# Edge network kernel on eight cores: products of x with 128 rows in place of 65

## The chip, the cores and the metric

The kernel runs on the eight cores of one Trainium2 chip. Each core takes 8 of the 64 graphs, and no core waits for another. The metric is the device time of the slowest core, in microseconds (us): 246.73 us is the median of three runs of the kernel before.

## The reference, cut to what matters

```python
# x: (64, 128, 64)   adj: (64, 128, 128)   hidden size 128, everything in float32
e_in = concat([x_i broadcast, x_j broadcast])           # (b, j, i, 128)
node2edge = relu(e_in @ W_e1 + b_e1)
edge2edge = relu(node2edge @ W_e2 + b_e2)
out = einsum('bij,bijh->bjh', adj, edge2edge)
out = relu(out @ W_n1 + b_n1)
out = relu(out @ W_n2 + b_n2)
out = concat([x, out]) @ W_out + b_out
x = layernorm(x + out)
```

The first layer splits into two products of x, `v = W_e1[64:]^T x` and `u = W_e1[:64]^T x + b_e1`, so that an edge (j, i) has `relu(v_i + u_j)`. The bias is a 65th row of the weights, against a row of ones under x. So every product of x sums over 65 rows: 64 features and the ones.

## The kernel before

Hidden units lie on the 128 partitions. The work is cut in tiles of 8 values of j (8 x 128 = 1024 edges), 16 tiles per graph, 128 tiles per core; two tiles are a pair. For each pair GpSimd (POOL) adds v and u into a slot of `y_ring` (L307, 128x2048), ScalarE (ACT) makes the relu in place (L344), and TensorE (PE) multiplies by `W_e2` in four halves of 512 columns (L585) into `z_ps`. VectorE (DVE) takes each half with max and the product with the adjacency, summing over i (L481); for the even ones of some couples of j it leaves the product in `prod`, and ACT sums those (L354). POOL subtracts the sums that were made together (L291). Per group of graphs the node layers run on PE between tiles (L615, L619, L623), then the output product (L595 for x, L632 for the hidden part) and the layer norm. SyncE (SP) issues all DMAs in one queue.

Each engine has its order of instructions written out by hand, and the engines run ahead of each other as far as the rings allow: `y_ring` has 5 slots, `z_ps` 3 tiles, `prod` 4 tiles.

What the change touches:

- `first_pack` (65 partitions, 384 columns) holds the two weights `w_v`, `w_u` and the first graph's x. `first_products` (L537 to L540) multiplies them at the start of the program: `early_v` and `early_u` for VectorE, then `first_ps`, which ACT copies to `first_vu` (L403). POOL's first L307 waits for that copy (`first_saved`).
- Ahead of them `keep_busy(WARM)` runs 12 bf16 products of a constant of ones, 128 rows by 256 columns (L637), with results that nobody reads, and one more behind them. Then come tile 0 in pieces of 256 columns (L582) and the rest in pieces of 512 (L585).
- `x_sb` (65 partitions, 8 graphs, 128) holds x for the other graphs. `vu_products` (L552) multiplies it in four parts behind tiles 8, 29, 52 and 84; `out_x_product` (L595) uses it with `w_out_x` from `out_sb`, to which POOL adds the identity once (L312, behind pair 15) and which ACT then centres (L374, L378).
- DVE and POOL have almost nothing to do before the first products: three memsets on DVE (L441 to L443), and on POOL only the four constants of the prologue.

A float32 product is two records in the trace, and so is each of its weight loads (PEld).

Of the kernel before, what the change touches and what calls it, by code (L numbers as in the profile page):

```python
# [29 lines left out]
DMA = 16  # L30
# [15 lines left out]
def build_gnn(nc, x_ones, adj_t, adj_rows, adj_n, adj_first, pack, edge_pack, node_pack, out_pack, out):  # L46
    K, B, N = x_ones.shape
    F = K - 1
    H = edge_pack.shape[0]
    TILES = N // TJ  # L50
    PAIRS = TILES // 2
    ALL = TILES * B
# [5 lines left out]
    with ExitStack() as ctx:  # L58
        def sb(name, shape, dt=F32):
            return ctx.enter_context(nc.sbuf_tensor(name, shape, dt))  # L60
# [4 lines left out]
        def sem(name):  # L65
            return ctx.enter_context(nc.semaphore(name))

        first_pack = sb("first_pack", [K, 2 * H + N])
        w_v, w_u = first_pack[:, 0:H], first_pack[:, H:2 * H]
        first_x = first_pack[:, 2 * H:2 * H + N]  # L70
        edge_sb = sb("edge_sb", [H, H + 1])
# [2 lines left out]
        w_n1, w_n2 = node_sb[:, 0:H], node_sb[:, H:2 * H]  # L74
        w_out_h = node_sb[:, 2 * H:2 * H + F]
        b_n1, b_n2 = node_sb[:, 2 * H + F:2 * H + F + 1], node_sb[:, 2 * H + F + 1:2 * H + F + 2]
        out_sb = sb("out_sb", [K, 2 * F])
        w_out_x, eye = out_sb[:, 0:F], out_sb[:, F:2 * F]
        neg_b_e2 = sb("neg_b_e2", [H, 1])
        mean_x = sb("mean_x", [K, 1])  # L80
        mean_h = sb("mean_h", [H, 1])
        spare_x = sb("spare_x", [K, F])
        spare_h = sb("spare_h", [H, F])

        x_sb = sb("x_sb", [K, B, N])
        adj_nat = sb("adj_nat", [N, B, N])
        adj_wide = sb("adj_wide", [H, A_RING, CHUNK, TJ, N])
        first_vu = sb("first_vu", [H, 2, N])
# [15 lines left out]
        root_in = sb("root_in", [N, 1])  # L104
# [17 lines left out]
        x0_in = sem("x0_in")  # L122
# [2 lines left out]
        eps_set = sem("eps_set")  # L125
        tile_in = [sem(f"tile_in_{t}") for t in range(FIRST_TILES)]
        adj_in = [sem(f"adj_in_{s}") for s in range(A_RING)]
        early_done = sem("early_done")
        vu_done = sem("vu_done")
        first_saved = sem("first_saved")  # L130
# [97 lines left out]
        @block.sync  # L228
        def _(sp):
            def first_tile(t):  # L230
                dst = adj_wide[:, t // CHUNK, t % CHUNK].rearrange("p j i -> p (j i)")
                sp.dma_start(dst, adj_first[t]).then_inc(tile_in[t], DMA)

            def x_part(part):
                some = slice(*PARTS[part])
                sp.dma_start(x_sb[:, some], x_ones[:, some]).then_inc(x_in[part], DMA)

            def nat_part(g):
                some = slice(GROUPS[g][0], GROUPS[g][-1] + 1)
                sp.dma_start(adj_nat[:, some], adj_n[:, some]).then_inc(adj_nat_in[g], DMA)  # L240

            def adj_chunk(c):
                if c >= A_RING:
                    sp.wait_ge(z_free, freed((c - A_RING) * CHUNK + CHUNK - 1, 1))
                b, q = divmod(c, TILES // CHUNK)
                if c < ROW_CHUNKS:
                    src = adj_rows[c - FIRST_TILES // CHUNK]
                else:
                    src = adj_t[b, q * CHUNK * TJ:(q + 1) * CHUNK * TJ, :].rearrange("j i -> (j i)").partition_broadcast(H)
                sp.dma_start(adj_wide[:, c % A_RING].rearrange("p t j i -> p (t j i)"), src  # L250
                             ).then_inc(adj_in[c % A_RING], DMA)

            def store(g):
                first, size = GROUPS[g][0], len(GROUPS[g])
                sp.wait_ge(norm_step, NORM * (g + 1))
                sp.dma_start(out[first:first + size].rearrange("b n f -> n b f"), y_out[:, g % 2, 0:size, :]
                             ).then_inc(stored[g % 2], DMA)

            sp.dma_start(first_pack[:], pack).then_inc(first_pack_in, DMA)
            sp.dma_start(edge_sb[:], edge_pack).then_inc(edge_pack_in, DMA)  # L260
            for t in range(FIRST_TILES):
                first_tile(t)
                if t == 5:
                    x_part(0)
            for c in range(FIRST_TILES // CHUNK, CHUNKS):
                adj_chunk(c)
                if c in X_CHUNK:
                    x_part(X_CHUNK.index(c) + 1)
                if c in NAT_CHUNK:
                    nat_part(NAT_CHUNK.index(c))  # L270
                if c == X0_CHUNK:
                    sp.dma_start(x_sb[:, 0:1], x_ones[:, 0:1]).then_inc(x0_in, DMA)
                if c == PACK_CHUNK:
                    sp.dma_start(node_sb[:], node_pack).then_inc(node_pack_in, DMA)
                    sp.dma_start(out_sb[:], out_pack).then_inc(out_pack_in, DMA)
                if c == 40:
                    store(0)
                if c == 56:
                    store(1)
            for g in range(2, LAST + 1):  # L280
                store(g)
            sp.wait_ge(stored[0], DMA * (LAST // 2 + 1))
            sp.wait_ge(stored[1], DMA * ((LAST + 1) // 2))

        @block.gpsimd
        def _(pool):
            def rest(b):
                pool.wait_ge(first_saved_of, b + 1)
                for piece in pieces(b):
                    first, second = of_couples(agg[:, b, :], piece, 0), of_couples(agg[:, b, :], piece, 1)  # L290
                    ins = nc.gpsimd.tensor_tensor(second, second, first, ALU.subtract)  # L291
                ins.then_inc(rest_set, 1)

            for pair in range(FIRST_Y // 2, PAIRS * B):
                b, p = divmod(pair, PAIRS)
                if pair == FIRST_Y // 2:
                    pool.wait_ge(first_saved, 1)
                if b and p == 0:
                    pool.wait_ge(vu_saved, (b + 1) // 2)
                if pair >= Y_RING:  # L300
                    pool.wait_ge(z_ready, 4 * (pair - Y_RING + 1))
                lo, at = max(0, FIRST_Y - 2 * pair) * TJ, p * 2 * TJ
                y = y_ring[:, pair % Y_RING, lo:, :]
                shape = [H, 2 * TJ - lo, N]
                each_v = v_of(b).unsqueeze(1).broadcast_to(shape)
                each_u = u_of(b)[:, at + lo:at + 2 * TJ].unsqueeze(2).broadcast_to(shape)
                nc.gpsimd.tensor_tensor(y, each_v, each_u, ALU.add).then_inc(y_sum, 1)  # L307
                if b and p == POOL_REST:
                    rest(b - 1)
                if pair == ADD_EYE:  # L310
                    pool.wait_ge(out_pack_in, DMA)
                    nc.gpsimd.tensor_tensor(w_out_x, w_out_x, eye, ALU.add).then_inc(eye_added, 1)  # L312
            rest(B - 1)
            pool.wait_ge(first_summed, ALL)
            pool.wait_ge(z_free, freed(ALL - 1, 0))
            piece = (TILES - END, TILES, END_COUPLES)
            first, second = of_couples(agg[:, B - 1, :], piece, 0), of_couples(agg[:, B - 1, :], piece, 1)
            nc.gpsimd.tensor_tensor(second, second, first, ALU.subtract).then_inc(rest_set, 1)
# [119 lines left out]

        @block.vector
        def _(dve):  # L440
            nc.vector.memset(zeros[:], 0.0).then_inc(zeros_set, 1)  # L441
            nc.vector.memset(root_in[:], 1.0).then_inc(root_in_set, 1)
            nc.vector.memset(four_eps[:], 4.0 * LN_EPS).then_inc(eps_set, 1)  # L443

            dve.wait_ge(early_done, 1)
# [88 lines left out]
        def _(pe):  # L534
            def first_products():
                pe.wait_ge(first_pack_in, DMA)
                nc.tensor.matmul(early_v, w_v, first_x, start=True, stop=True)  # L537
                nc.tensor.matmul(early_u, w_u, first_x[:, 0:DVE_EARLY], start=True, stop=True).then_inc(early_done, 1)  # L538
                nc.tensor.matmul(first_ps[:, 0:N], w_v, first_x, start=True, stop=True)  # L539
                nc.tensor.matmul(first_ps[:, N:2 * N], w_u, first_x, start=True, stop=True).then_inc(vu_done, 1)  # L540

            def vu_products(part):
                lo, hi = PARTS[part]
                pe.wait_ge(x_in[part], DMA)
                if part == 0:
                    pe.wait_ge(first_saved, 1)
                if part == 1:
                    pe.wait_ge(rows_saved, 1)
                if part > 1:
                    pe.wait_ge(norm_step, NORM * (part - 1))  # L550
                for side, w in enumerate((w_v, w_u)):
                    ins = nc.tensor.matmul(node_bank[:, side * 2 * N:(side * 2 + hi - lo) * N], w,  # L552
                                           flat(x_sb[:, lo:hi]), start=True, stop=True)
                ins.then_inc(vu_done, 1)
# [155 lines left out]
```

## Time and profile before

| | us |
|---|---|
| median of 3 runs | 246.73 (246.72 to 246.85) |
| the profiled execution, its own time | 247.05 |
| span of the slowest core in it (core 1) | 245.3 |
| spans of the eight cores | 243.3 to 245.3 |
| PE busy on core 1 | 239.5 (98%) |
| DVE, ACT, POOL busy on core 1 | 234.2, 233.6, 223.9 |

The span runs from a core's first to its last instruction; the time of an execution is 1.75 us longer. Four engines are over 90% busy, so busy shares alone say little on which one sets the end. The views used below are the spans core by core, the instructions of the first microseconds on several cores, and the chain of work that ended last, which can be followed on any core, not only the slowest.

### The profile page before, as it was taken

What the parts mean: (1) busy time and instruction counts of PE and PEld (TensorE: products, weight loads), DVE (VectorE), ACT (ScalarE), POOL (GpSimd) and SP (SyncE); (2) the same over time, 40 slices, a digit from 0 to 9 for tenths busy, and PEclk for the clock granted to TensorE, in tenths of its full rate; (3) what the DMA queues carried; (4) which work ended last, traced back from release to release, by engine and by line L of the source; (5) the groups of instructions that cost most, each with busy time, mean ns of one, the idle gap of its engine ahead of it and who ended that gap; (6) DMA issues with size and microseconds to landing.
All of it is one profiled execution on the core that took longest, in us unless ns stands there. A gap on an engine that the chain in (4) does not pass through costs nothing.

```text
span 245.3 us, 3895 instructions; the slowest of 8 cores (243.3 to 245.3 us)
## 1 busy us (share of the span) xinstructions
PE 239.5 (98%) x619; PEld 115.1 (47%) x619; DVE 234.2 (95%) x1310; ACT 233.6 (95%) x917; POOL 223.9 (91%) x77
## 2 busy tenths in 40 slices
PE   8999999999999999999999999999999999999982
PEld 7545444445445454544444445444444545444452
DVE  3999999999999989999999998999999999999992
ACT  3989999999999999999999998999999999999992
POOL 1999999999999999999999999999999999999300
PEclk9999999999999999999999999999999999999997
DMA  5999999999999999999999999999999999981000
GB/s 112 317 304 322 357 337 330 336 347 321 328 343 338 353 306 331 307 314 256 344 333 288 272 320 313 325 301 288 281 335 297 304 274 314 281 332 41 3 0 11
DMA packets 12763, 68.78 MB, mean 280 GB/s; under 512 B 2427, under 2 KB 3778, under 8 KB 5314
## 3 DMA queue, kind: packets, MB, share of 16 engines
q1 hardware_dynamic: 12738, 68.53, 87.9%
q14 instruction: 20, 0.16, 0.3%
q8 instruction: 5, 0.08, 0.1%
HBM read 68.26 MB, written 0.26 MB: 279 GB/s over the span
## 4 chain that ended last, share of the span: by engine, by line
PE 96%; DVE 2%; ACT 0%; issue 0%; DVEq 0%; ACTq 0%
PE z_ps L585 88%; PE z_ps L582 1%; PE node_bank L552 1%; PE z_ps L637 1%; DVE z_ps L481 1%; DVE prod L481 1%; PE node_bank L619 1%; PE node_bank L615 1%; PE node_bank L632 1%; PE node_bank L623 1%; PE node_bank L595 0%; PE node_bank L539 0%; DVE y_out L516 0%; PE act_bank L623 0%; PE act_bank L619 0%
## 5 line engine op out<-in xcount | busy, mean ns | idle before, releaser
L585 PE MATMUL z_ps<-y_ring,edge_sb 128*128 128x512 f32 x506 | 220.7, 594 | 0.0
L307 POOL TENSOR_TENSOR y_ring<-vu 128x2048 f32<-128x2048 f32 x56 | 200.2, 3609 | 0.0
L481 DVE SCALAR_TENSOR_TENSOR prod<-z_ps,neg_b_e,adj_wide 128x256 f32<-128x256 f32 x392 | 167.9, 477 | 2.5 <-issue 2.0
L585 PEld LDWEIGHTS z_ps<-y_ring,edge_sb 128*128 128x128 f32 x506 | 96.1, 191 | 114.5 <-issue 98.3
L344 ACT ACTIVATE y_ring<-y_ring 128x2048 f32<-128x2048 f32 x62 | 122.3, 1972 | 1.1 <-POOL y_ring L307 0.7
L354 ACT ACTIVATE prod<-prod 128x128 f32<-128x128 f32 x392 | 109.2, 386 | 1.0 <-DVE prod L481 0.2
L354 ACT ACTIVATION_READ_ACCUMULATOR prod<-prod 128x1 f32 x392 | 83.8, 247 | 0.0
L481 DVE SCALAR_TENSOR_TENSOR z_ps<-z_ps,neg_b_e,adj_wide 128x128 f32<-128x128 f32 x240 | 74.5, 351 | 0.0
L481 DVE DVE_READ_ACCUMULATOR z_ps<-z_ps,neg_b_e,adj_wide 128x1 f32 x240 | 33.0, 138 | 0.0
L481 DVE DVE_READ_ACCUMULATOR prod<-z_ps,neg_b_e,adj_wide 128x1 f32 x392 | 31.2, 80 | 0.0
L307 POOL TENSOR_TENSOR y_ring<-first_vu 128x2048 f32<-128x2048 f32 x6 | 21.4, 3608 | 5.3 <-ACT first_vu L403 5.3
L291 POOL TENSOR_TENSOR agg<-agg 128x48 f32<-128x48 f32 (+2 forms) x9 | 2.3, 260 | 8.8 <-ACT agg L360 8.8
L327 ACT ACTIVATE y_ring<-first_vu 128x128 f32<-128x128 f32 x16 | 4.8, 387 | 0.0
L450 DVE TENSOR_SCALAR y_ring<-act_bank 128x128 f32<-128x128 f32 x6 | 1.7, 347 | 3.2 <-PE act_bank L538 3.2
L384 ACT ACTIVATE node<-node_bank,node_sb 128x256 f32<-128x256 f32 (+1 forms) x8 | 3.9, 488 | 0.0
L637 PE MATMUL z_ps<-const-bfloat16-1.0 128*128 128x256 bf16 x13 | 3.1, 417 | 0.8 <-PEq L703 0.8
L552 PEld LDWEIGHTS node_bank<-x_sb,first_pack 65*128 65x128 f32 x16 | 2.9, 190 | 2.1 <-issue 1.9
L552 PE MATMUL node_bank<-x_sb,first_pack 65*128 65x256 f32 (+1 forms) x16 | 3.7, 352 | 0.0
L582 PE MATMUL z_ps<-y_ring,edge_sb 128*128 128x256 f32 x8 | 3.6, 634 | 0.0
L403 ACT ACTIVATE first_vu<-node_bank 128x256 f32<-128x256 f32 x1 | 0.4, 385 | 3.0 <-PE node_bank L540 3.0
L595 PEld LDWEIGHTS node_bank<-out_sb,x_sb 65*128 65x128 f32 x14 | 2.4, 191 | 1.4 <-issue 1.4
L493 DVE TENSOR_SCALAR var<-total 128x1 f32<-128x1 f32 x8 | 0.9, 148 | 2.1 <-ACT squares L394 2.1
(72 smaller groups left out, 55.9 us busy)
## 6 DMA issues: line engine op xcount, KB each, us to landing
adj_wide<-adj_t SPq DMA_DIRECT2D x40, 1024.0 KB, 30.9
adj_wide<-adj_rows SPq DMA_DIRECT2D x18, 1024.0 KB, 27.2
adj_wide<-adj_first SPq DMA_DIRECT2D x12, 512.0 KB, 12.0
adj_nat<-adj_n SPq DMA_DIRECT2D x3, 128.0 KB, 30.8
x_sb<-x_ones SPq DMA_DIRECT2D x3, 65.0 KB
out<-y_out SPq DMA_DIRECT2D x3, 64.0 KB, 30.1
node_sb<-node_pack SPq DMA_DIRECT2D x1, 161.0 KB, 24.4
adj_nat<-adj_n SPq DMA_DIRECT2D x2, 64.0 KB, 28.3
```

Source lines behind the costliest of these rows:

```text
L307: nc.gpsimd.tensor_tensor(y, each_v, each_u, ALU.add).then_inc(y_sum, 1)
L327: ins = nc.scalar.activation(first_y_of(j), first_vu[:, 0, :], ACT.Relu, bias=first_vu[:, 1, j:j + 1])
L344: nc.scalar.activation(slot, slot, ACT.Relu).then_inc(y_ready, 1)
L354: ins = nc.scalar.activation(p, p, ACT.Copy, accum_out=to)
L384: nc.scalar.activation(dst[:, 0:cols], node_ps(g)[:, 0:cols], ACT.Relu, bias=bias).then_inc(node_act, 1)
L481: ins = nc.vector.scalar_tensor_tensor(out=prod[:, tile % P_RING, n:last + 1, :] if paired(tile, n) else e, in0=e, scalar=neg_b_e2[:], in1 ...
L552: ins = nc.tensor.matmul(node_bank[:, side * 2 * N:(side * 2 + hi - lo) * N], w, flat(x_sb[:, lo:hi]), start=True, stop=True)
L582: ins = nc.tensor.matmul(rows(z[:, n:n + 2]), w_e2, rows(y[:, n:n + 2]), start=True, stop=True)
L585: nc.tensor.matmul(rows(z), w_e2, rows(y), start=True, stop=True).then_inc(z_ready, 1)
L615: nc.tensor.matmul(node_ps(g)[:, 0:cols], b_rows[:], flat(adj_nat[:, first:first + size]), start=True, stop=False)
L619: nc.tensor.matmul(node_ps(g)[:, 0:cols], w_n1, flat(agg[:, first:first + size]), start=False, stop=True).then_inc(node_mm, 1)
L637: nc.tensor.matmul(rows(z_ps[:, 0, 0:2, :]), ones[:, 0:H], ones, start=True, stop=True)
```

## The change

Every tile that holds rows of x or of its weights (`first_pack`, `x_sb`, `out_sb`, and the small `mean_x` and `spare_x`) gets 128 partitions in place of 65. The 65 rows of data go to partitions 63 to 127, and partitions 0 to 62 are set to zero on the chip: of `first_pack` by a memset on DVE, the first instruction there, and of `x_sb` and `out_sb` by two memsets on POOL. The products name the whole tiles and so have 128 rows. The numbers computed are the same.

```diff
+    BLANK = H - K
-        first_pack = sb("first_pack", [K, 2 * H + N])
+        first_pack = sb("first_pack", [H, 2 * H + N])
-        out_sb = sb("out_sb", [K, 2 * F])
+        out_sb = sb("out_sb", [H, 2 * F])
-        x_sb = sb("x_sb", [K, B, N])
+        x_sb = sb("x_sb", [H, B, N])
...
-                sp.dma_start(x_sb[:, some], x_ones[:, some]).then_inc(x_in[part], DMA)
+                sp.dma_start(x_sb[BLANK:, some], x_ones[:, some]).then_inc(x_in[part], DMA)
-            sp.dma_start(first_pack[:], pack).then_inc(first_pack_in, DMA)
+            sp.dma_start(first_pack[BLANK:], pack).then_inc(first_pack_in, DMA)
-                    sp.dma_start(out_sb[:], out_pack).then_inc(out_pack_in, DMA)
+                    sp.dma_start(out_sb[BLANK:], out_pack).then_inc(out_pack_in, DMA)
...
+            nc.gpsimd.memset(x_sb[0:BLANK], 0.0).then_inc(x_blank_set, 1)
+            nc.gpsimd.memset(out_sb[0:BLANK], 0.0).then_inc(x_blank_set, 1)
...
                     pool.wait_ge(out_pack_in, DMA)
+                    pool.wait_ge(x_blank_set, 2)
                     nc.gpsimd.tensor_tensor(w_out_x, w_out_x, eye, ALU.add).then_inc(eye_added, 1)
...
+            nc.vector.memset(first_pack[0:BLANK], 0.0).then_inc(pack_blank_set, 1)
+            nc.vector.memset(root_in[:], 1.0).then_inc(root_in_set, 1)
             nc.vector.memset(zeros[:], 0.0).then_inc(zeros_set, 1)
-            nc.vector.memset(root_in[:], 1.0).then_inc(root_in_set, 1)
...
                 pe.wait_ge(first_pack_in, DMA)
+                pe.wait_ge(pack_blank_set, 1)
...
                 if part == 0:
+                    pe.wait_ge(x_blank_set, 1)
                     pe.wait_ge(first_saved, 1)
```

On PE no instruction is added or moved; the first product gets a second wait. PE at the start of the program, before:

```order
L637 MATMUL z_ps<-const-bfloat16-1.0 128x256 x12
L537 MATMUL act_bank<-first_pack 128x128 [waits first_pack_in]
L538 MATMUL act_bank<-first_pack 128x6
L539 MATMUL node_bank<-first_pack 128x128
L540 MATMUL node_bank<-first_pack 128x128
```

and of the changed kernel:

```order
L646 MATMUL z_ps<-const-bfloat16-1.0 128x256 x12
L545 MATMUL act_bank<-first_pack 128x128 [waits pack_blank_set,first_pack_in]
L546 MATMUL act_bank<-first_pack 128x6
L547 MATMUL node_bank<-first_pack 128x128
L548 MATMUL node_bank<-first_pack 128x128
```

The shapes here are those of the results, which stay; the rows summed over go from 65 to 128. POOL at its start, before (the branch is the end of the prologue):

```order
L703 MEMSET const-uint8-127 128x1
L285 UNCONDITIONAL_BRANCH [waits barrier_Pool_Activation_PE_DVE_SP_gather]
L307 ISA
L307 TENSOR_TENSOR y_ring<-first_vu 128x2048 [waits first_saved]
L307 TENSOR_TENSOR y_ring<-first_vu 128x2048 x2
```

and of the changed kernel:

```order
L712 MEMSET const-uint8-127 128x1
L288 UNCONDITIONAL_BRANCH [waits barrier_Pool_Activation_PE_DVE_SP_gather]
L297 MEMSET x_sb 63x1024
L298 MEMSET out_sb 63x128
L312 ISA
L312 TENSOR_TENSOR y_ring<-first_vu 128x2048 [waits first_saved]
```

The two memsets stand between the prologue and the first sum of v and u.

## Rows read from the trace of the kernel before

**Rows 1.** Page: busy time, share of the span, instructions of each engine, core 1.
```profile
PE 239.5 (98%) x619; PEld 115.1 (47%) x619; DVE 234.2 (95%) x1310; ACT 233.6 (95%) x917; POOL 223.9 (91%) x77
```
**Rows 2.** Spans and mean granted TensorE clock, core by core.
```profile
core 0: 243.4 us, clock 0.992
core 1: 245.3 us, clock 0.994
core 2: 244.3 us, clock 0.992
core 3: 243.3 us, clock 0.992
...
core 5: 243.7 us, clock 0.993
```
**Rows 3.** Chain that ended last, core 1: start us, us, what.
```profile
5.42 3.41 PE z_ps L582 x8
8.83 14.44 PE z_ps L585 x32
23.27 0.86 PE node_bank L552 x4
...
46.45 0.22 PE node_bank L560 x2
```
**Rows 4.** The same chain on core 2.
```profile
5.42 3.15 PE z_ps L582 x8
8.56 13.73 PE z_ps L585 x32
...
45.48 0.22 PE node_bank L560 x2
```
**Rows 5.** The same chain on core 0.
```profile
5.27 13.84 POOL y_ring L307 x4
...
32.03 1.81 ACT y_ring L344
...
33.88 10.77 PE z_ps L585 x24
44.65 0.22 PE node_bank L560 x2
```
**Rows 6.** PE, core 1, in order of time: start us, us, instruction, rows*columns of weights.
```profile
3.29 0.64 PE L537 MATMUL act_bank<-first_pack 65*128 65x128 f32 x2
...
5.21 3.62 PE L582 MATMUL z_ps<-y_ring,edge_sb 128*128 128x256 f32 x8
```
**Rows 7.** The same on core 3.
```profile
0.78 2.72 PE L637 MATMUL z_ps<-const-bfloat16-1.0 128*128 128x256 bf16 x12 [0.78 <-PEq L703]
...
4.85 2.09 PE L582 MATMUL z_ps<-y_ring,edge_sb 128*128 128x256 f32 x8
```
**Rows 8.** First sums of POOL on cores 3, 1 and 4, in order of time.
```profile
5.10 17.87 POOL L307 TENSOR_TENSOR y_ring<-first_vu 128x2048 f32<-128x2048 f32 x5 [4.65 <-ACT first_vu L403]
...
5.71 17.87 POOL L307 TENSOR_TENSOR y_ring<-first_vu 128x2048 f32<-128x2048 f32 x5 [5.26 <-ACT first_vu L403]
...
5.79 14.31 POOL L307 TENSOR_TENSOR y_ring<-first_vu 128x2048 f32<-128x2048 f32 x4 [5.34 <-ACT first_vu L403]
```
**Rows 9.** Groups by shape on core 1: count, busy us, mean ns, idle before.
```profile
L552 PE MATMUL node_bank<-x_sb,first_pack 65*128 65x256 f32 x12 | 3.1, 378 | 0.0
L615 PE MATMUL node_bank<-adj_nat,b_rows 128*128 128x256 f32 x6 | 1.8, 379 | 0.0
L291 POOL TENSOR_TENSOR agg<-agg 128x48 f32<-128x48 f32 x7 | 1.9, 268 | 0.0
L318 POOL TENSOR_TENSOR agg<-agg 128x4 f32<-128x4 f32 x1 | 0.2, 202 | 1.0 <-ACT prod L354 1.0
L441 DVE MEMSET zeros<- 128x128 uint32 x1 | 0.2, 165 | 0.8 <-PEq L703 0.8
```
**Rows 10.** Weight loads of the first product on core 4, in order of time.
```profile
3.21 0.50 PEld L537 LDWEIGHTS act_bank<-first_pack 65*128 65x128 f32 x2 [0.20 <-DMA first_pack<-pack]
```

More of the change, by code:

```diff
@@ L76, in build_gnn @@
         b_n1, b_n2 = node_sb[:, 2 * H + F:2 * H + F + 1], node_sb[:, 2 * H + F + 1:2 * H + F + 2]
-        out_sb = sb("out_sb", [K, 2 * F])
+        out_sb = sb("out_sb", [H, 2 * F])
         w_out_x, eye = out_sb[:, 0:F], out_sb[:, F:2 * F]
         neg_b_e2 = sb("neg_b_e2", [H, 1])
-        mean_x = sb("mean_x", [K, 1])
+        mean_x = sb("mean_x", [H, 1])
         mean_h = sb("mean_h", [H, 1])
-        spare_x = sb("spare_x", [K, F])
+        spare_x = sb("spare_x", [H, F])
         spare_h = sb("spare_h", [H, F])
-        x_sb = sb("x_sb", [K, B, N])
+        x_sb = sb("x_sb", [H, B, N])
         adj_nat = sb("adj_nat", [N, B, N])
@@ L127, in build_gnn @@
         adj_in = [sem(f"adj_in_{s}") for s in range(A_RING)]
+        pack_blank_set = sem("pack_blank_set")
+        x_blank_set = sem("x_blank_set")
         early_done = sem("early_done")
@@ L271, in _ @@
                 if c == X0_CHUNK:
-                    sp.dma_start(x_sb[:, 0:1], x_ones[:, 0:1]).then_inc(x0_in, DMA)
+                    sp.dma_start(x_sb[BLANK:, 0:1], x_ones[:, 0:1]).then_inc(x0_in, DMA)
                 if c == PACK_CHUNK:
                     sp.dma_start(node_sb[:], node_pack).then_inc(node_pack_in, DMA)
-                    sp.dma_start(out_sb[:], out_pack).then_inc(out_pack_in, DMA)
+                    sp.dma_start(out_sb[BLANK:], out_pack).then_inc(out_pack_in, DMA)
                 if c == 40:
```

## The prediction

> **What bounds the kernel now.** I read the page's busy line first [rows 1]: PE 98%, three other engines above 90%. That says only that the engines are balanced. So I went to the spans core by core [rows 2], since the slowest core is the metric and all cores run the same program. They are not alike: cores 0, 3 and 5 end at 243.3 to 243.7 us, core 2 at 244.3, core 1 at 245.3. Data, DMA and program are the same in size everywhere, so something in the run itself differs by 2 us.
>
> The chain of work that ended last says where. On core 1 it is PE from beginning to end: L582 at 5.42, then L585 and the small products without a gap [rows 3]. On core 0 it is another chain: POOL's sums from 5.27 on, ACT's relu at 32.03, and PE only from 33.88 [rows 5]. From there on both are PE alone, and the same product L560 starts at 46.45 on core 1, 45.48 on core 2 and 44.65 on core 0 [rows 3 to 5]. So the whole difference between the cores arises ahead of 34 us, and what follows is the same PE stream everywhere.
>
> It arises in PE's clock. The eight records of L582 take 3.62 us on core 1 and 2.09 us on core 3 [rows 6, 7]. In the chains a record of 256 columns costs 3.41 / 8 = 0.426 us on core 1 (256 columns in two passes at 1.2 GHz), and L552, of the same 256 columns, 0.86 / 4 = 0.215 us later on (2.4 GHz) [rows 3]. The page's clock row doesn't show this, as it starts with the first change on record; the lengths of the products do. On core 3 the clock had risen before 4.85. On core 2, L582 took 3.15 in the chain in place of 3.41 [rows 4]: the last 0.26 us ran at double speed, so it rose at 8.56 - 0.26 = 8.3. On core 1 it rose later: its 32 records of L585 took 14.44 us where core 2's took 13.73 [rows 3, 4]; a loss of 0.71 is 1.42 us at the lower level, so it rose at 8.83 + 1.42 = 10.2. PE had worked without idle time from 0.78 on in all of these cores: 12 products of ones with 128 rows until 3.50, the products of 65 rows until 5.2, products of 128 rows again [rows 3, 6, 7]. Either the rise came before the 65-row products were over, or only after 3 us and more of 128-row ones. No core has it in between. That is what speaks for the row count: a stretch with 65-row products in it holds the rise back, though PE is busy.
>
> **What the change does to the clock.** It makes those products 128 rows high, so the stretch ahead of the rise looks like what ran before the rises that did come. Then the late cores should get their clock somewhere between 3.5 and about 7 us, as cores 0, 3 and 5 do in their way. What is that worth? For PE alone each microsecond at 1.2 GHz costs half of one. Core 1 with a rise at 7 in place of 10.2 would save 1.6 us. But PE then meets the other chain, and cores 0 and 3 tell where: they end 243.4 - 5.27 = 238.1 and 243.3 - 5.10 = 238.2 us after POOL's first sum [rows 2, 5, 8]. This chain is POOL and ACT until 34 us and knows nothing of PE's clock except through its start. POOL starts at 5.71 on core 1 and 5.79 on core 4 [rows 8], because there the first products run at 1.2 GHz; with a rise behind 5.2 this stays. So the slowest core ends at 5.79 + 238.2 = 244.0, if the pack lands as late there as now (PE's weight load sat 0.20 us idle for it [rows 10]), against 245.3. **Gain 1.3 us.** How early must the rise be for that? Core 2 starts L560 at 45.48. The POOL chain would give 44.65 + (5.71 - 5.27) = 45.09. The 0.39 between them are 0.78 us of the lower level: a rise before 8.3 - 0.8 = 7.5 is enough, and one at 5.5 brings no more than one at 7.
>
> There is a rule against this reading. The Trainium skill, TensorE: Matmul & The Clock Gate, section Terms, says of the block that sets the clock that it "watches PE busy-ness". If busy time alone counted, rows would not matter and the sum of this part would be 0. Core 1, busy without a gap from 0.78 like core 3 and yet over 5 us later at its clock, speaks against taking it so simply.
>
> **The products themselves.** L552 with 65 rows takes 378 ns a record, L615 with 128 rows and the same columns 379 [rows 9]. 16 records of L552, 16 of L595 and 8 of the first products change by 0 in either direction. The first 128-row products at 2.4 GHz stand directly behind 65-row ones in the chain without any gap, so no switch between the two is there to be saved.
>
> **The memset on DVE.** 384 columns against 128 in 165 ns [rows 9]: at most 0.5 us, begun at 0.84, over by 1.4. PE reaches its first product at 3.50 or when the pack lands at 3.1 to 3.2. Cost 0, cover 1.7 us. `root_in` follows it at 1.4, and ACT's table load hides that. If the second wait cost PE something, it would be hundredths.
>
> **The memsets on POOL**, 1024 and 128 columns of 63 partitions. They start near 0.8 and POOL waits for `first_saved` until 5.7 anyway. No such memset is in the trace. Lower bound 0.1 us. From L318 to L291, 44 more columns cost 66 ns, 1.5 ns each, so 1152 columns 1.7 us; if all of L291's 5.6 ns per column were real, 6.4 us. I take 1.7, over at 2.6, cost 0. The upper bound would end at 7.2 and push POOL's start by 1.4. I count a third of it, 0.5 us, in the range. PE's wait for `x_blank_set` at 23 us and POOL's at L312 behind pair 15 find both long done: 0. The DMAs move the same bytes to other partitions: 0, with a rival below.
>
> **Sum.** Span 245.3 - 1.3 = 244.0. Around the span lie 247.05 - 245.3 = 1.75 us, and the median of the runs is 0.32 below the profiled execution. So 244.0 + 1.75 - 0.32 = **245.4 us**. When a clock rises differs from core to core and surely from run to run; a maximum over eight cores smooths that, as the narrow 246.72 to 246.85 shows.
>
> **Rivals.**
> (B) *Rows don't matter to the clock, or rows of zeros don't count.* For it: the rule above; and three against five cores could be chance. Against: the constant ones ahead of it, in which no value changes, are followed by a rise on core 3. It gives 246.7.
> (C) *The rise comes earlier on most cores, but one still gets it at 8.3 or later*, say because the product of 6 columns, nearly empty, also holds it back. Then the slowest core is like core 2 or a bit behind it, 244.3 to 244.9: 245.7 to 246.3.
> (D) *The pack lands later.* Its 65 rows now go to partitions 63 to 127. PE's first product waits for it, and behind it the copy L403 and POOL's whole chain, microsecond for microsecond. The cover is 0.3 us (3.2 to 3.5). From a landing at 3.5 + 1.3 = 4.8 on the gain is gone, and slower by 0.2% needs 5.3: 247.2 and more. An idle PE ahead of it might also lose its rise. Against: same count and size of rows, and nothing else in the queues so early.
>
> **How the numbers follow.** A, as forecast, 0.74, with its own range of 244.7 (all cores rise ahead of 4.9 and end like core 3 or 5, span 243.3 to 243.7) to 246.0 (POOL's start pushed by 0.5). B 0.13. C 0.06. D 0.07. The range that leaves out two in ten goes from 244.7 to 246.3, A and C together. About 0.2% (0.49 us) is what a measurement of this kernel can tell from no change. Faster by more than that, below 246.24: A and most of C, 0.79. Same: B and the rest, 0.14. Slower: D, 0.07.
>
> **What would show it.** Right: on every core L582's eight records take well under 3.4 us, or the first L585 records are 0.43 apart from the start; the spans of the cores lie between 243.3 and 244.0; the chain of the slowest core goes through POOL's L307 and ACT's L344 until 34 us, and POOL starts by 5.8. B: L582 at 3.6 us and spans above 244.7 on some cores as now. C: one such core. D: idle time of PE's weight load for the pack. The step on the memsets fails if POOL's end beyond 5 us. Wrong altogether would be a change of the spans with the same lengths of L582.

## The result, and the profile after

| us | before | changed |
|---|---|---|
| median of 6 runs each | 246.79 (246.72 to 246.94) | 245.77 (245.74 to 246.26) |
| profiled execution | 247.05 | 245.81 |
| span of its slowest core | 245.3 | 244.0 |
| spans of its eight cores | 243.3 to 245.3 | 243.2 to 244.0 |

The ratio is 0.9958, 95% interval 0.9948 to 0.9968: 1.0 us faster, where 1.3 was forecast. The time lies in the range, and the span of the slowest core is the 244.0 of the forecast. In one of the six executions, the one of 246.26, core 5 ended at 244.5 while the others ended by 243.9; no trace of it was kept, so the reason stays open. In some comparisons below, single executions ran in a slow state (a die at a lower granted clock, or over 1.5% above the fastest), and these are left out of the ratios.

The chain of the slowest core (core 3 of the changed kernel, start us, us, what) is now the one that only three cores had before:

```profile
3.51 0.64 PE act_bank L545 x2
...
5.39 0.39 ACT first_vu L409
...
5.85 13.78 POOL y_ring L312 x4
...
32.62 1.81 ACT y_ring L350
34.42 0.04 issue
34.47 10.77 PE z_ps L594 x24
45.24 0.22 PE node_bank L569 x2
```

It answers to [rows 5]. POOL's first sum starts at 5.85, and 5.85 + 238.2 = 244.05. The small PE product (now L569) starts at 45.24, where core 1 had it at 46.45 [rows 3].

The clock shows in tile 0's products of 256 columns (now L591), on cores 1, 2 and 5 of the changed kernel, in order of time; they answer to [rows 6, 7]:

```profile
5.31 2.00 PE L591 MATMUL z_ps<-y_ring,edge_sb 128*128 128x256 f32 x8
...
5.22 2.26 PE L591 MATMUL z_ps<-y_ring,edge_sb 128*128 128x256 f32 x8
...
5.21 2.49 PE L591 MATMUL z_ps<-y_ring,edge_sb 128*128 128x256 f32 x8
```

2.49 is the longest of the eight cores; before, four had 3.62. With a part of these records at 1.2 GHz and the rest at 2.4, core 5 rose about 1 us into them, near 6.4 us. That is the last rise of the eight. Two cores (0 and 4) rose before 4.9, as three did before. Between 4.9 and 8.1 us, where no core of the kernel before had its rise, the other six now have it.

From here on, times of the rise are those at which the trace's clock record begins. The prediction worked them out from the lengths of the products, which puts them about 0.1 us later: 8.3 and 10.2 for cores 2 and 1 of the kernel before, where the record has 8.16 and 10.12.

The pieces that were costed at nothing. Core 3's POOL and the wait of its weight load for the pack, in order of time:

```profile
0.75 0.94 POOL L297 MEMSET x_sb<- 63x1024 f32 x1 [0.29 <-POOLq L712]
1.63 0.20 POOL L298 MEMSET out_sb<- 63x128 f32 x1
...
3.35 0.50 PEld L545 LDWEIGHTS act_bank<-first_pack 128*128 128x128 f32 x2 [0.32 <-DMA first_pack<-pack]
```

POOL is done at 1.8, four microseconds ahead of its first sum; DVE's memset of `first_pack` ran from 0.89 for 0.38. The later products cost what they did (groups by shape, core 3, against [rows 9]):

```profile
L561 PE MATMUL node_bank<-x_sb,first_pack 128*128 128x256 f32 x12 | 3.1, 379 | 0.0
```

### The profile page after: what moved, and what is told of

Its sections match the earlier page's. It is cut to its first block, busy times and chain, and to the rows that moved or that the text cites. A ratio compares the mean times of both kernels' runs of the same rounds, so it can differ in the third digit from the quotient of the medians.

```text
span 244.0 us, 3900 instructions; the slowest of 8 cores (243.2 to 244.0 us)
## 1 busy us (share of the span) xinstructions
PE 238.0 (98%) x619; PEld 112.9 (46%) x619; DVE 233.9 (96%) x1311; ACT 232.8 (95%) x917; POOL 225.0 (92%) x79
## 4 chain that ended last, share of the span: by engine, by line
PE 84%; POOL 7%; ACT 5%; DVE 2%; issue 1%; DVEq 0%; ACTq 0%
PE z_ps L594 78%; POOL y_ring L312 7%; ACT y_ring L350 2%; ACT prod L360 2%; PE z_ps L646 1%; PE node_bank L561 1%; DVE z_ps L488 1%; DVE prod L488 1%; PE node_bank L628 1%; PE node_bank L624 1%; PE node_bank L641 1%; PE node_bank L632 1%; PE node_bank L604 0%; PE act_bank L545 0%; PE node_bank L547 0%
## 5 line engine op out<-in xcount | busy, mean ns | idle before, releaser
L350 ACT ACTIVATE y_ring<-y_ring 128x2048 f32<-128x2048 f32 x62 | 124.5, 2007 | 2.7 <-POOL y_ring L312 1.5
L360 ACT ACTIVATION_READ_ACCUMULATOR prod<-prod 128x1 f32 x392 | 89.6, 284 | 0.0
L488 DVE SCALAR_TENSOR_TENSOR z_ps<-z_ps,neg_b_e,adj_wide 128x128 f32<-128x128 f32 x240 | 75.6, 360 | 0.0
L488 DVE DVE_READ_ACCUMULATOR z_ps<-z_ps,neg_b_e,adj_wide 128x1 f32 x240 | 35.3, 147 | 0.0
L488 DVE DVE_READ_ACCUMULATOR prod<-z_ps,neg_b_e,adj_wide 128x1 f32 x392 | 34.6, 88 | 0.0
L561 PEld LDWEIGHTS node_bank<-x_sb,first_pack 128*128 128x128 f32 x16 | 2.9, 190 | 2.1 <-issue 1.9
L561 PE MATMUL node_bank<-x_sb,first_pack 128*128 128x256 f32 (+1 forms) x16 | 3.7, 353 | 0.0
L604 PEld LDWEIGHTS node_bank<-out_sb,x_sb 128*128 128x128 f32 x14 | 2.4, 191 | 1.4 <-issue 1.4
L641 PE MATMUL node_bank<-node_sb,node 128*128 128x64 f32 x14 | 2.7, 275 | 0.0
```

The source lines that it names most:

```text
L350: nc.scalar.activation(slot, slot, ACT.Relu).then_inc(y_ready, 1)
L360: ins = nc.scalar.activation(p, p, ACT.Copy, accum_out=to)
L488: ins = nc.vector.scalar_tensor_tensor(out=prod[:, tile % P_RING, n:last + 1, :] if paired(tile, n) else e, in0=e, scalar=neg_b_e2[:], in1 ...
L641: mm = nc.tensor.matmul(dev_ps(g)[:, k * F:(k + 1) * F], node2[:, k * N:(k + 1) * N], w_out_h, start=False, stop=True)
```

## The experiments

Two theories stood at the start. The forecast's: the rows of the four first products decide when TensorE's clock rises, and after the rise POOL's chain is the bound. Against it: a shift of the first instructions, or the nearly empty product of six columns, or the later products of x.

**1. The first products alone.** `first_pack` as in the changed kernel; `x_sb` and `out_sb` with 65 rows, and a second 65-row copy of the weights for L552.

```diff
-        x_sb = sb("x_sb", [H, B, N])
+        x_sb = sb("x_sb", [K, B, N])
+        w_late = sb("w_late", [K, 2 * H])
...
-                for side, w in enumerate((w_v, w_u)):
+                for side, w in enumerate((w_late[:, 0:H], w_late[:, H:2 * H])):
```

> Only first_pack is padded to 128 rows; x_sb, out_sb and the weights of the later products of x (a second copy, loaded behind the sixth first tile) keep 65. Theory (the first products' rows decide when PE's clock rises, the later products cost the same with 65 or 128 rows): all of the change's gain, 245.8 us, spans 243.2 to 244.1, POOL and ACT on the slowest core's chain until 34 us. Rival (part of the gain comes from the later products or their 128-row operands): between 245.8 and 246.8.

Its ratio was 0.9952 (0.9934 to 0.9969), but from two undisturbed executions only (245.77 and 245.73), so it ran again on another chip, beside the changed kernel.

> The first products alone with 128 rows, a second time, since most of its runs were disturbed. Theory of the first products' rows: the same as the changed kernel within 0.1 us, 245.8. Rival: some of the gain missing.

245.74 us, ratio 0.9957 (0.9945 to 0.9970).

> The changed kernel itself, as the measure for the next three on the same chip. In the swap and 11-product runs some cores of 244.3 to 246.6 us had VectorE waiting for adjacency DMAs, which the first run of the changed kernel showed once (1.2 us on core 7, no loss). If that is the chip's state and not the kernels', this one shows it too wherever they do; else it stays at 245.7 to 245.9 us.

The changed kernel in the same place: 245.74 us, 0.9956 (0.9943 to 0.9970). The first products hold the whole gain. The second sentence of this expectation belongs to experiment 6.

**2. The other half alone.** `first_pack` with 65 rows, all later products of x with 128.

```diff
-        first_pack = sb("first_pack", [H, 2 * H + N])
+        first_pack = sb("first_pack", [K, 2 * H + N])
...
+        w_late = sb("w_late", [H, 2 * H])
...
+            nc.gpsimd.memset(w_late[0:BLANK], 0.0).then_inc(x_blank_set, 1)
```

> The other half alone: first_pack keeps 65 rows, x_sb, out_sb and a second copy of the weights for the later products have 128. Theory of the first products' rows: none of the gain, 246.8 us, some cores with L582's eight records at 3.6 us and a span above 244.3. Rival (later products give it): 245.8.

Ratio 0.9998 (0.9990 to 1.0007). Seven of its eight cores rose between 8.3 and 10.2 us. Its slowest core, 3, has the old picture in order of time:

```profile
4.57 0.63 PE L549 MATMUL node_bank<-first_pack 65*128 65x128 f32 x2
5.00 0.42 PE L648 MATMUL z_ps<-const-bfloat16-1.0 128*128 128x256 bf16 x1
5.21 3.62 PE L593 MATMUL z_ps<-y_ring,edge_sb 128*128 128x256 f32 x8
```

**3. The memsets and waits alone**, on tiles of their own, with 65 rows everywhere.

```diff
+            nc.gpsimd.memset(blank_b[:], 0.0).then_inc(x_blank_set, 1)
+            nc.gpsimd.memset(blank_c[:], 0.0).then_inc(x_blank_set, 1)
...
+            nc.vector.memset(blank_a[:], 0.0).then_inc(pack_blank_set, 1)
...
+                pe.wait_ge(pack_blank_set, 1)
```

> The kernel before with the change's three memsets (into tiles of their own), their semaphores and all its added waits, and 65 rows everywhere. Theory: 246.8 us, no difference, since DVE's memset is over by 1.3 us and POOL's by 1.9. Rival (the gain comes from a shift of the first instructions, not from rows): 245.8. Price of the memsets if any were on the path: above 246.8.

Ratio 1.0004 (0.9995 to 1.0013). They cost nothing and bring nothing. So it isn't the shift of the first instructions.

**4. Columns instead of rows.** The kernel before, with the product of 6 columns widened to 128.

```diff
-early_v, early_u = act_bank[:, 0:N], act_bank[:, N:N + DVE_EARLY]
+early_v, early_u = act_bank[:, 0:N], act_bank[:, N:2 * N]
...
-                nc.tensor.matmul(early_u, w_u, first_x[:, 0:DVE_EARLY], start=True, stop=True)
+                nc.tensor.matmul(early_u, w_u, first_x, start=True, stop=True)
```

> The kernel before, but the product early_u has 128 columns in place of 6, so that the first products leave no nearly empty stretch; all still with 65 rows. Its two records take 0.43 us in place of 0.23, so all behind it starts 0.2 us later. Theory of rows: the clock rises as late as before, 246.9 us (before plus 0.1 to 0.2). Rival (not rows but the columns of the nearly empty product hold the clock back): the rises come ahead of 7 us, PE meets POOL's chain which starts 0.2 us later, 246.0 us.

Ratio 1.0000 (0.9991 to 1.0009). Core 5 in order of time:

```profile
3.75 0.63 PE L538 MATMUL act_bank<-first_pack 65*128 65x128 f32 x2
...
5.25 3.69 PE L582 MATMUL z_ps<-y_ring,edge_sb 128*128 128x256 f32 x8
```

Four of the eight cores still rose between 8.9 and 10.1 us. The nearly empty product isn't what held the clock back. Nor did widening it move what follows by the 0.2 us expected: the records of tile 0 start at 5.21 to 5.25 on the late cores, as before.

**5. 96 rows, and 65 in the product of ones.** The first takes the changed kernel with 31 rows of zeros in place of 63; the second takes the kernel before and narrows the 13 products of ones instead.

```diff
-    BLANK = H - K
+    ROWS = 96
+    BLANK = ROWS - K
...
-nc.tensor.matmul(rows(z_ps[:, 0, 0:2, :]), ones[:, 0:H], ones, start=True, stop=True)
+nc.tensor.matmul(rows(z_ps[:, 0, 0:2, :]), ones[0:K, 0:H], ones[0:K], start=True, stop=True)
```

> The changed kernel with 96 rows in place of 128 in every product of x (31 rows of zeros, 65 of data). If every row counts for the clock, 96 stand between 65 and 128: most cores get the rise ahead of 7 us, some may not, 245.8 to 246.5 us. If rows count in groups of 32 (65 rows and 96 are both three groups), nothing is gained: 246.8 to 247.0 us, with cores whose L582-like records (256 columns, tile 0) take 3.6 us.

> The kernel before, but the 13 products of ones, whose result nobody reads, use 65 rows too. Theory of rows: no core gets the rise ahead of 5 us any more, the spans of 243.2 to 243.7 disappear, all cores end at 244.2 to 245.3 or a little above, and the slowest core stays the same or is up to 0.3 us later: 246.8 to 247.1 us. Rival (PE's busy time alone counts, early and late rises are chance): some cores still end at 243.2 to 243.7.

With 96 rows every one of the eight cores had its rise by about 6.3. The longest of tile 0's records are those of core 6:

```profile
5.22 2.42 PE L592 MATMUL z_ps<-y_ring,edge_sb 128*128 128x256 f32 x8
```

So 65 and 96 differ, and "groups of 32 rows" as the measure falls. The time is less clear, ratio 0.997 (0.9939 to 1.0002): in the profiled execution seven cores end at 243.3 to 244.1, and core 2 at 246.6 for another reason (next experiment).

With 65 rows in the ones too, no core of 88 undisturbed ones ended before 243.9, where the kernel before had one or more at 243.1 to 243.8 in all but one of its executions. The ratio is 1.0016 (0.9998 to 1.0033), towards slower. Its spans, core by core:

```profile
core 1: 245.3 us, clock 0.993
core 2: 244.0 us, clock 0.998
core 3: 244.1 us, clock 0.991
core 4: 245.5 us, clock 0.994
```

Core 4 ended later than any core of the profiled execution before. The first rise of the eight came near 7.6, on core 2. So the early rises of the kernel before depend on the 128 rows of the ones ahead of the products, and which core has one isn't chance alone. These two and experiment 2 show the same thing from three sides: 128 or 96 rows ahead of the rise bring it early, 65-row stretches delay it, zeros in the added rows are no hindrance. One thing wasn't separated: the padded rows also put the data on other partitions, and 65 rows at partitions 63 to 127 alone weren't run.

**6. Starting earlier: 11 products of ones in place of 12** in the changed kernel.

```diff
-WARM, WARM_NEXT = 12, 1
+WARM, WARM_NEXT = 11, 1
```

> The changed kernel with 11 products of ones ahead of the first products in place of 12. The pack lands at 3.1 to 3.35, and PE's 12 products end at 3.51, so the first product could start 0.2 earlier where the pack is in. If POOL's start sets the end: 0.1 to 0.2 us less, 245.6 us, and less on cores where the pack lands late. Rival (less 128-row work ahead delays the rise on some core beyond 7.5 us): 246 and more.

Ratio 0.9987 (0.9961 to 1.0014) on the first chip; the forecast of 245.6 missed there, as its lowest run was 245.53 but most were above 246. The clock wasn't the reason: cores 2 and 3 had their rises near 6 us. On core 3, which took 245.9, it was this (waits of VectorE: us in total, times, longest):

```profile
DVE prod L488 <- DMA adj_wide<-adj_first: 1.7, 2, 1.5
DVE prod L488 <- DMA adj_wide<-adj_rows: 1.2, 1, 1.2
```

The adjacency landed late. Its chain runs through a DMA of `adj_rows` that ends at 40.36, and only then PE:

```profile
12.42 27.94 DMA adj_wide<-adj_rows
40.36 0.02 issue
40.38 0.05 DVE prod L488
...
46.98 0.22 PE node_bank L569 x2
```

Core 2 of the 96-row run had 4.0 us of such waits, on `adj_t`, `adj_rows` and `adj_first`. The kernel before had cores at 246.9 to 247.6 in a few executions on this chip too. So it was asked again on another chip:

> 11 products of ones again, beside the changed kernel on one chip. If POOL's start sets the end, undisturbed runs are 0.15 to 0.2 us below the changed kernel's (its lowest run was 245.53 against 245.74). If PE's earlier progress meets the adjacency transfers, more runs of it than of the changed kernel are 246 and more and its median is not lower.

There it took 245.66 us (245.60 to 245.74), ratio 0.9954 (0.9941 to 0.9966), with the changed kernel at 245.74 (245.68 to 245.76). No core had such a stop. It is 0.08 us less than the changed kernel at the median, half of the forecast 0.15 to 0.2 or less, and the ranges of the two overlap. Whether a kernel that gets its clock earlier suffers more from late transfers on the first chip stays open: the changed kernel didn't run there beside it.

**7. Making POOL start earlier by order.** The changed kernel with the products for `first_vu` ahead of those for DVE; then the same with three products of ones in place of one behind them.

```diff
+                nc.tensor.matmul(first_ps[:, 0:N], w_v, first_x, start=True, stop=True)
+                nc.tensor.matmul(first_ps[:, N:2 * N], w_u, first_x, start=True, stop=True).then_inc(vu_done, 1)
                 nc.tensor.matmul(early_v, w_v, first_x, start=True, stop=True)
                 nc.tensor.matmul(early_u, w_u, first_x[:, 0:DVE_EARLY], start=True, stop=True).then_inc(early_done, 1)
-                nc.tensor.matmul(first_ps[:, 0:N], w_v, first_x, start=True, stop=True)
-                nc.tensor.matmul(first_ps[:, N:2 * N], w_u, first_x, start=True, stop=True).then_inc(vu_done, 1)
```

> The changed kernel with the two products that POOL and ACT wait for (first_ps) ahead of the two for DVE (early_v, early_u). The copy to first_vu and POOL's first sum start 0.65 us earlier, at 5.1, DVE's first sums 0.8 us later. If POOL's chain from its first sum to 34 us sets the end, the slowest core ends at 5.1 + 238.2 = 243.3 to 243.5: 245.1 to 245.3 us. Rival (DVE's later start makes PE wait for the first y and delays the rise, or DVE's own chain becomes the bound): no gain, 245.8 or more.

The swap lost the whole gain: ratio 1.0004 (0.9984 to 1.0024). My forecast of 245.1 to 245.3 missed by 2 us. POOL did start at 5.02 on core 4, but PE waited there for DVE's first sum, and the clock was late again although all rows were 128:

```profile
5.02 0.37 PE L646 MATMUL z_ps<-const-bfloat16-1.0 128*128 128x256 bf16 x1
5.97 3.75 PE L591 MATMUL z_ps<-y_ring,edge_sb 128*128 128x256 f32 x8 [0.57 <-DVE y_ring L457]
```

> The swapped order with 3 products of ones in place of 1 ahead of tile 0, so that PE isn't idle for the 0.57 us in which it waited there for DVE's first sums. If that idle time held the clock back, all cores rise ahead of 7.2 us now, and PE, which starts tile 0 at 5.97 in place of 5.42 and so meets no POOL chain, ends at 243.9 to 244.5 by the time of its rise: 246.0 to 246.3 us for the slowest. Rival (the order, not the idle time, holds it back): rises near 10 us and 247.3 us as with the swap alone.

With the idle time filled all eight cores rose by 6.7, and the median is 245.74 (245.43 to 246.28), ratio 0.9958 (0.9944 to 0.9972), beside 245.74 of the changed kernel. So idle time, not the order, had held the clock back; the two added products of ones and the idle time that they fill can't be told apart. Its core 0 is PE from tile 0 on:

```profile
5.82 2.41 PE z_ps L591 x8
8.23 13.73 PE z_ps L594 x32
21.96 0.86 PE node_bank L561 x4
22.82 22.32 PE z_ps L594 x52
45.14 0.22 PE node_bank L569 x2
```

POOL's chain is out of the way, and PE, which starts tile 0 at 5.82 where the changed kernel's core 5 has 5.42 in its chain, starts L569 at 45.14, only 0.1 us ahead of the 45.24 above. That is my second error about the swap: I priced the chain that got shorter and not the one next to it. The profiled slowest core came out at 243.9, the lower end of the 243.9 to 244.5 expected; the time expected from it, 246.0 to 246.3, was too high, as 245.74 was measured.

No version beats the changed kernel clearly; the 11 products of ones come nearest, within the noise.

## Why the prediction was right, and the term that was off

- **The cores differ by PE's clock, and rows are what holds the rise back.** Held, in the forecast's own signs (tile 0's records at 2.0 to 2.5 us on all cores) and in experiments 1 to 5. Rival B, in which rows don't count or rows of zeros don't, fell: 63 rows of zeros were as good as the ones ahead of them. The Trainium skill's sentence from TensorE: Matmul & The Clock Gate, section Terms, that the block that sets the clock "watches PE busy-ness", agrees with the trace as far as idle time goes (the swap, with 0.57 us of it). Busy time alone doesn't explain the rest: in experiments 2 and 4 PE was as busy as in the changed kernel, whose latest rise in two traces is at 6.6, and on seven and four of their eight cores the rise came at 8.3 to 10.2. Rival C, one core that still rises at 8.3 or later, didn't come in either trace. Its one candidate was the product of six columns, and widening that brought nothing (experiment 4, with 65 rows).
- **The gain ends where POOL's chain takes over.** Held: POOL's start, 5.85 where 5.79 was forecast, plus 238.2 gives the slowest span to 0.1 us. In five of six executions of the changed kernel the slowest core ended at 243.9 or 244.0. That fits a bound that doesn't depend on how late the rise comes.
- **A rise by 7.5 us is enough.** Held as far as seen. Rises up to 6.6 in the changed kernel ended at 243.9, and two later ones from the experiments lie on either side of 7.5. In the chains of core 1 of the first kernel with 11 products of ones (rise near 7.2) and of core 2 of the kernel with 65-row ones (rise near 7.6):

```profile
5.68 2.54 PE z_ps L591 x8
...
45.35 0.22 PE node_bank L569 x2
...
5.41 2.85 PE z_ps L582 x8
...
45.18 0.22 PE node_bank L560 x2
```

  POOL's first sum starts at 5.97 and at 5.70 there. By [rows 5] its chain would bring the small product to 44.65 + 5.97 - 5.27 = 45.35 on the first, which is what it has. On the second it would be 45.08, and PE has it 0.1 us later, at 45.18.
- **The memsets cost nothing.** Held: 0.94 and 0.20 us on POOL where 1.7 was taken for both, 0.38 on DVE where at most 0.5 was.
- **The products cost the same.** Held, 379 ns against 378.
- **The pack's landing (rival D).** It came at 3.35 on the slowest core where 3.21 was the latest shown before. The cover of 0.3 us was just used up. It isn't the change's doing as far as the runs show: the loads started between 3.08 and 3.38 in the kernel of experiment 5 that has the 65-row layout, and at 3.09 to 3.26 in the changed kernel's second run.
- **The step that missed: from the span to the time.** The forecast took 0.32 us off because the median of before lay 0.32 under its profiled execution. That difference was no constant. What stays nearly constant is the time less the slowest core's span: 1.74 to 1.91 us in the nine executions of the kernel before that ran beside the changed kernel's second run, and 1.75 to 1.84 in that run. The slowest span itself went from 244.7 to 245.3 in those nine. In the kernel before, the slowest core is the one whose clock rose last, and the profiled execution had drawn a late one, 10.1 us. The term belonged to PE's chain and vanishes with it: the changed kernel's profiled execution, 245.81, is 0.04 above its median. Without the term the sum is 244.0 + 1.75 = 245.75, and 245.77 was measured. For the same reason the gain against the median is 1.0 and not 1.3.

## What to carry to other kernels

Where eight cores run one program and end 2 us apart, compare their chains before trusting that of the last core: the cores that end early show what the late ones could reach and which bound waits there. To have TensorE's full clock early, give everything ahead of the rise many rows, zeros if need be (128 and 96 did it here, 65 did not), and leave no idle time there; a product with few rows is no filler. And when an offset between a profiled execution and the median is carried over a change, ask whether what causes it survives.

## What the runs showed that I had not expected

96 rows were enough for a rise by 6.3 us on all eight cores, 65 were not. An idle time of 0.57 us on PE undid what the rows had brought: rises near 10 us on four of eight cores (L591 at 3.75 us). And the adjacency transfers are near the bound: on one chip single cores of several kernels, the one before too, ended 1 to 3 us late, and in the traces looked at VectorE waited for these transfers there; on another chip none of the changed kernel's cores did.
